# Projected keys copied straight into the stacked layout, and a second scratch place for the first 12 row maxima

## What was changed

The DRAM scratch of the keys goes, and with it its four stores and nine loads. Each group is now copied by three DMAs of 32 partitions by 4 KB, straight from `k_out_hi`/`k_out_lo` into the stack (24 in all). What waited for the stores waits for these copies: ScalarE's `split_wq(2)` for all four sets of groups, the first writer of `junk1` for sets 0 and 1. The odd ones of the first 12 rows write to `early_junk`, which lies over value tiles 6 and 7, and `junk1` is first written by row 13.

```diff
@@ -53,6 +53,7 @@
 
 V_ROWS = ((0, 0, 0), (0, 0, 0), (1, 1, 1), (1, 1, 1), (1, 1, 1), (1, 1, 1), (1, 1, 1), (1, 1, 1))
 Q2_ROWS = (3, 2)
+EARLY_ROWS = 12
 K_FIRST = 4
 
 CHAINS = [5] * (NX - 2) + [4, 3]
@@ -106,7 +107,7 @@
 
 def cross_attention(nc, xT, x_rows, ctxT, mask, maskT, wq, wk, wv, bq, bk, bv, wo, bo, gamma, beta, identity, out):
     dram = lambda name, shape: nc.dram_tensor(name, shape, F32, kind="Internal").ap()
-    q_scratch, k_scratch = dram("q_scratch", [NX, 2, P, CH]), dram("k_scratch", [2, E, L])
+    q_scratch = dram("q_scratch", [NX, 2, P, CH])
     stats_dim = nc.vector.BN_STATS_DIM
     NC = H // CH
 
@@ -143,6 +144,7 @@
         o_raw, o_n = at("o_raw", [P, CH], F32, 148), at("o_n", [P, CH], F32, 150)
 
         wk_raw, bv_r = at("wk_raw", [P, 4, E], F32, 152), at("bv_r", [P, E], F32, 154)
+        early_junk = at("early_junk", [P, L], BF16, 142)
         mask_junk = at("mask_junk", [P, CH], BF16, 155)
         junk = [at("junk0", [P, L], BF16, 152), at("junk1", [P, L], BF16, 146)]
 
@@ -204,7 +206,7 @@
         wq_hi_done, wq_lo_done, wv_hi_done, wv_lo_done = sem("wq_hi_done"), sem("wq_lo_done"), sem("wv_hi_done"), sem("wv_lo_done")
         q_projected, k_projected, v_projected = sem("q_projected"), sem("k_projected"), sem("v_projected")
         q_out1, q_out2, k_out1, k_out2, v_added = sem("q_out1"), sem("q_out2"), sem("k_out1"), sem("k_out2"), sem("v_added")
-        q_stored, k_stored, k_loaded = sem("q_stored"), sems("k_stored", 2), sems("k_loaded", 4)
+        q_stored, k_loaded = sem("q_stored"), sems("k_loaded", 4)
         bks_set, consts_set, ones_set = sem("bks_set"), sem("consts_set"), sem("ones_set")
         mask_summed, mask_met, flag_step = sem("mask_summed"), sem("mask_met"), sem("flag_step")
 
@@ -275,17 +277,10 @@
             def stack_k(i):
 
                 first, end = K_SETS[i]
-                for row, (part, out_part) in enumerate(((0, k_out_hi), (1, k_out_lo), (0, k_out_hi))):
-                    to = f32(k_stack[row * D:(row + 1) * D, first:end])
-                    if i == 0:
-                        src = f32(out_part[0:D, 0:1])
-                    else:
-                        src = k_scratch[part, first * D:end * D].rearrange("(g d) l -> d g l", d=D)
-                    sp.dma_start(to, src).then_inc(k_loaded[i], 16)
-
-            def store_k(m):
-                for part, src in enumerate((k_out_hi, k_out_lo)):
-                    sp.dma_start(k_scratch[part, m * P:(m + 1) * P], f32(src[:, m])).then_inc(k_stored[m], 16)
+                for g in range(first, end):
+                    at = g * D % P
+                    for row, part in enumerate((k_out_hi, k_out_lo, k_out_hi)):
+                        sp.dma_start(f32(k_stack[row * D:(row + 1) * D, g]), f32(part[at:at + D, g * D // P])).then_inc(k_loaded[i], 16)
 
             def store_q(m):
                 sp.wait_ge(q_out2, m + 1)
@@ -322,17 +317,13 @@
             sp.wait_ge(x_lo_done, X_PIECES)
             sp.wait_ge(k_out2, 2)
             stack_k(0)
-            store_k(0)
-            sp.wait_ge(k_out2, 4)
-            store_k(1)
             load_wq(2)
             load_mask(3)
-            sp.wait_ge(k_stored[0], 32)
             stack_k(1)
             store_q(1)
             stack_q(1)
             sp.wait_ge(wv_lo_done, 1)
-            sp.wait_ge(k_stored[1], 32)
+            sp.wait_ge(k_out2, 4)
             stack_k(2)
             stack_k(3)
             load_wq(3)
@@ -404,7 +395,8 @@
                 t, h = divmod(r, HEADS)
                 if r == 0:
                     pe.wait_ge(q_loaded[x % 3], ring(x, 3, 48))
-                    pe.wait_ge(k_loaded[K_SET_OF[x]], 48)
+                    first, end = K_SETS[K_SET_OF[x]]
+                    pe.wait_ge(k_loaded[K_SET_OF[x]], 48 * (end - first))
                     if x == 0:
                         pe.wait_ge(k_out2, 4)
                 wait(pe, q_maxed, ROWS * x + r - 1)
@@ -590,8 +582,8 @@
                 if m == 1:
                     act.wait_ge(q_projected, 1)
                 elif m == 2:
-                    for half in range(2):
-                        act.wait_ge(k_stored[half], 32)
+                    for i, (first, end) in enumerate(K_SETS):
+                        act.wait_ge(k_loaded[i], 48 * (end - first))
                 else:
                     wait(act, q_projected, m - 1)
                 nc.scalar.activation(wq_hi[wq_slot(m)][:], wq_raw[:], ACT.Copy).then_inc(wq_hi_done, 1)
@@ -805,10 +797,12 @@
                 t, h = divmod(r, HEADS)
                 if x == 0 and h == 0:
                     dve.wait_ge(mask_in[t], 16)
-                if (x, r) == (0, 1):
-                    dve.wait_ge(k_stored[0], 32)
+                early = x == 0 and r < EARLY_ROWS
+                if (x, r) == (0, EARLY_ROWS + 1):
+                    for i in range(2):
+                        dve.wait_ge(k_loaded[i], 48 * (K_SETS[i][1] - K_SETS[i][0]))
                 wait_before(dve, q_scored, ROWS * x + r + 1, seen)
-                nc.vector.tensor_tensor_reduce(out=junk[r % 2][:], in0=sc_q[r % 2][:], in1=mask_q[:, t], scale=1.0, scalar=LOWEST,
+                nc.vector.tensor_tensor_reduce(out=(early_junk if early and r % 2 else junk[r % 2])[:], in0=sc_q[r % 2][:], in1=mask_q[:, t], scale=1.0, scalar=LOWEST,
                                                op0=ALU.add, op1=ALU.max,
                                                accum_out=row_max[:, x % 2, h * TT + t:h * TT + t + 1]).then_inc(q_maxed, 1)
                 if r == ROWS - 1:
```

## The program it belongs to

```python
q = hidden @ Wq + bq;  k = ctx @ Wk + bk;  v = ctx @ Wv + bv      # k, v: 256 wide, 8 groups
scores = einsum('bkgld,bksd->bkgls', q, k) / sqrt(32) + mask
out = einsum('bkgls,bksd->bkgld', softmax(scores), v) @ Wo + bo
x = out + hidden
return (x - mean(x)) * rsqrt(var(x) + 1e-6) * gamma + beta
```

## Where the time went without the edit

| | before |
|---|---|
| median of 3 runs (lowest, highest) | 401.67 us (400.33, 428.79) |
| profiled execution: time, span of slowest core | 400.33 us, 398.5 us |
| spans of the 8 cores | 389.8 to 398.5 us |
| busy: TensorE, VectorE, GpSimd, ScalarE | 363.4, 306.6, 228.8, 196.4 us |
| chain that ended last: TensorE, DMA, VectorE, issue | 50%, 19%, 18%, 6% |
| on that chain: q_scratch<-q_out_lo, wq_raw<-wq, k_scratch<-k_out_lo | 7%, 3%, 2% |
| GB/s moved in the five slices from 40 to 90 us | 221, 241, 249, 165, 137 |
| a copy of 128 KB from k_out_hi into k_stack, issue to landing | 5.2 us |
| a ScalarE cast of query weights (wq_hi<-wq_raw, 128x1024) | 1061 ns |

### One profiled run, no edit

How to read it: one execution, slowest core, us unless ns; L and a number is a source line. 1 busy time by engine, 2 the same in 40 slices (tenths; PEclk the granted TensorE clock), 3 DMA queues, 4 the chain that set the end, 5 groups by cost and what they waited for, 6 DMA issues and landing times.

```text
span 398.5 us, 5090 instructions; the slowest of 8 cores (389.8 to 398.5 us)
## 1 busy us (share of the span) xinstructions
PE 363.4 (91%) x1826; PEld 220.4 (55%) x1826; DVE 306.6 (77%) x440; ACT 196.4 (49%) x356; POOL 228.8 (57%) x93
## 2 busy tenths in 40 slices
PE   2999969988999989999999998999699799999992
PEld 1878959864465436535544553564344243378881
DVE  2685549884879798888889886887787865994984
ACT  3666602016665646665673665467276586612000
POOL 0000600000998998899799699969938929970000
PEclk9999999999999999999999999999699899999998
DMA  7999999750510420131041013004089060000121
GB/s 178 293 294 304 221 241 249 165 137 2 134 54 0 127 62 2 51 80 56 1 132 57 1 53 80 2 2 132 2 252 323 8 213 0 2 0 2 53 105 53
DMA packets 17709, 41.06 MB, mean 103 GB/s; under 512 B 2448, under 2 KB 3984, under 8 KB 17424
## 3 DMA queue, kind: packets, MB, share of 16 engines
q1 hardware_dynamic: 17680, 40.71, 36.3%
HBM read 31.79 MB, written 8.39 MB: 101 GB/s over the span
## 4 chain that ended last, share of the span: by engine, by line
PE 50%; DMA 19%; DVE 18%; issue 6%; SPq 6%; ACT 1%; DVEq 0%; ACTq 0%
PE sc_k L464 12%; PE out_misc L475 11%; PE sc_q L412 10%; DMA q_scratch<-q_out_lo 7%; PE out_misc L378 6%; DMA ctx_raw<-ctxT 5%; DVE junk L811 4%; DMA wq_raw<-wq 3%; PE sc_q L556 3%; PE out_misc L556 3%; PE sc_k L556 3%; DMA k_scratch<-k_out_lo 2%; DMA q_stack<-q_scratch 2%; PE out_misc L489 2%; DVE wq_lo L768 2%
## 5 line engine op out<-in xcount | busy, mean ns | idle before, releaser
L742 POOL TENSOR_TENSOR probs<-probs 128x1024 f32<-128x1024 f32 x84 | 209.3, 2513 | 86.0 <-PE out_misc L475 68.8
L811 DVE CUSTOM_DVE_ANT_0 junk<-sc_q,mask_q 128x1024 bf16<-128x1024 f32 x128 | 152.6, 1220 | 42.0 <-PE sc_q L412 35.8
L669 ACT ACTIVATE probs<-sc_k 128x512 f32<-128x512 f32 x236 | 128.3, 596 | 82.1 <-PE sc_k L464 79.2
L464 PE MATMUL sc_k<-q_stack,k_stack 98*128 98x512 f32 x236 | 87.4, 445 | 3.2 <-ACT probs L669 2.7
L412 PE MATMUL sc_q<-k_stack,q_stack 96*128 96x512 f32 x256 | 76.7, 404 | 10.6 <-DVE row_max L811 7.7
L464 PEld LDWEIGHTS sc_k<-q_stack,k_stack 98*128 98x128 f32 x236 | 39.8, 191 | 75.9 <-ACT probs L669 60.4
L475 PE MATMUL out_misc<-probs,v_sb 128*32 128x512 f32 x512 | 69.9, 619 | 0.1
L412 PEld LDWEIGHTS sc_q<-k_stack,q_stack 96*128 96x128 f32 x256 | 46.7, 191 | 25.2 <-DVE row_max L811 12.4
L735 POOL MEMSET k_stack<- 2x8192 f32 x1 | 6.9, 6943 | 41.5 <-DVE wv_lo L796 41.5
L475 PEld LDWEIGHTS out_misc<-probs,v_sb 128*32 128x32 f32 x512 | 10.2, 109 | 19.8 <-issue 18.5
L854 DVE TENSOR_TENSOR probs<-probs 128x1024 f32<-128x1024 f32 x14 | 19.0, 1390 | 2.6 <-PE out_misc L475 2.6
(11 more groups left out here) (105 smaller groups left out, 486.3 us busy)
## 6 DMA issues: line engine op xcount, KB each, us to landing
q_stack<-q_scratch SPq DMA_DIRECT2D x24, 256.0 KB, 4.2
ctx_raw<-ctxT SPq DMA_DIRECT2D x16, 256.0 KB, 9.4
wq_raw<-wq SPq DMA_DIRECT2D x8, 512.0 KB, 5.6
wo_raw<-wo SPq DMA_DIRECT2D x8, 512.0 KB, 11.8
x_raw<-xT SPq DMA_DIRECT2D x4, 512.0 KB, 10.3
mask_q<-mask SPq DMA_DIRECT2D x4, 512.0 KB, 11.7
q_scratch<-q_out_hi SPq DMA_DIRECT2D x8, 256.0 KB, 2.1
q_scratch<-q_out_lo SPq DMA_DIRECT2D x8, 256.0 KB, 2.5
```

What stands on the lines that cost most here:

```text
L464: nc.tensor.matmul(k_bank(x, s, h), k_stack[0:R, x, s * P:(s + 1) * P], q_stack[x % 3][0:R, h], start=True, stop=True).then_inc(k_scored, 1)
L669: nc.scalar.activation(probs[:, s, h], k_bank(x, s, h), ACT.Exp).then_inc(exp_done, 1)
L742: nc.gpsimd.tensor_tensor(flat(to)[:, cols], flat(tile)[:, cols], flat(to)[:, cols], ALU.add).then_inc(key_added, 1)
L811: nc.vector.tensor_tensor_reduce(out=junk[r % 2][:], in0=sc_q[r % 2][:], in1=mask_q[:, t], scale=1.0, scalar=LOWEST, op0=ALU.add, op1=ALU.max,
```

## Expected

Up to about 90 us VectorE's row maxima were taken to bound the kernel. Row 6 coming 12 us later, less 2.5 us coming back, gave net 9.5 us over about 401: 410.5 us, range 404 to 416.

## Timing with the edit

The edit cost 2.5% of the run time.

| | before | after |
|---|---|---|
| median | 401.0 us (397.37 to 428.79, 4 runs) | 411.57 us (408.41 to 412.7, 4 runs) |
| profiled execution: time, span of slowest core | 400.33, 398.5 us | 411.07, 409.3 us |
| mean span of the 8 cores in it | 394.3 us | 404.25 us |

The ratio is 1.0251, with a 95% interval of 1.0148 to 1.0353: the change made the kernel about 10 us slower, and the interval leaves open whether that is more or less than 2%.

The account below looks back on a forecast made before the run.

Parts of the forecast that it names:

- The wait and what stands behind it: ScalarE's wq_hi 2 cast waits for all four key sets; VectorE's split and row 6 follow, 12 us later, near 76.8.
- When the copies land: Last key copy, behind the queries' DRAM round trip: issued near 69.5 us, landing near 74.5, about 5 us per copy.
- what the queries' round trip through DRAM gains: Vanished 4 x 512 KB key stores took some 8.6 us of transfer, so the query store should land near 62.5 us.
- 17 rows behind it shift as a whole: VectorE's row maxima behind the late row 6 all move with it, by 12 us.
- What comes back: Late load of query weight 3 and issue behind it pass before the last rows are scored, worth 2 to 3 us.
- The removed wait: VectorE's second row maximum no longer waits for the key store; first six rows finish near 60, 3.6 us earlier.
- The way in which the time would not be slower: Copies and query round trip land by 62 to 64 us, ScalarE casts about as before, 3.6 us stay: 398 us.

## Looking back

### Why the prediction was right, and where a step of it failed

**The cause, and it was forecast.** The change makes ScalarE's cast of the query weights of block 2 wait for the copies of all key sets, because its destination overlays the projected keys, and the last copies stand behind the queries' round trip through DRAM. VectorE's row maxima 6 to 22 stand behind the split that needs the cast. In the changed kernel the cast started at 70.1 us instead of 60.2, row 6 at 72.3 instead of 62.9, and the mean span grew from 394.3 to 404.3 us (means over eight cores). With this wait alone put into the kernel before, it took 419.5 us. With the cast left late and only the split moved behind row 14, the changed kernel took 398 us and the loss was gone. With the last copies issued ahead of the round trip, it took 403.7 and 406.3 us. The wait and what stands behind it were forecast rightly. That the forecast of 410.5 us came within about 1 us of the 411.57 is partly luck: three misses, told below, nearly cancel. The cast was placed 2.8 us too late, a loss of 2.7 us behind it was left out, and 1.1 us too much was given back.

**When the copies land: 3 us too late.** The prediction put the query store's landing near 62.5 us, the last copy's issue near 69.5 and the cast at about 74.5; on the slowest core they were 59.5, 68.0 and 71.7. The mis-sized term is what the queries' round trip through DRAM gains from the 2.1 MB of key stores that vanished: 8.6 us were taken off the store's landing near 71, and it came 11.6 us earlier, since the store was issued 6.3 us earlier (53.19 instead of 59.50) and landed in 6.4 us instead of 11.6. Two smaller terms were off as well: the twelve issues behind the reload took 7.7 us and not 5.6, and the last copy landed within 3.7 us and not 5 (the median of the copies of 128 KB was 4.6).

**"17 rows behind it shift as a whole": this step failed.** The prediction moved all of row maxima 6 to 22 by the same 12 us. Row 6 came 9.25 us later than before on the slowest cores, row 15 11.95 us. TensorE had stood idle for 12.3 us, its granted clock was 0.50 (1.2 GHz) from 72 to 80 us, and rows 6 to 15 took 14.8 us instead of 12.1. The prediction had the stretch bound by VectorE's row maxima alone, which leaves no place for such a loss; but in the kernel before TensorE set the pace from row 10 on (1.42 us a row), so its clock counts. In the kernel in which TensorE did needless matmuls through the wait, the clock held on two cores and these rows took 12.15 us there, 13.6 to 13.7 where it did not hold. So a stall of VectorE and TensorE together has a second price of about 2 us behind it (2.7 us on the slowest core), and it offset most of the 3 us by which the cast was placed too late. The Trainium skill's page "TensorE: Matmul & The Clock Gate", in "Part 1: The HAM clock gate", has 1.2 GHz as the clock of an idle or cold array; the 0.50 here, behind 12.3 us of idleness, agrees.

**What comes back: less than said.** The prediction gave 2 to 3 us back, since ScalarE would no longer be late with the next query weights. The first exponential was 8.7 us later against row 15's 11.95, so 3.3 us did come back there. But before, ScalarE had made up part of its lateness at once, with six exponentials without a gap from 90.71; at GpSimd's first add, near the start of the softmax rounds (99.56 before, 110.10 after), 1.4 us were left.

**The removed wait: right, and worth nothing here.** The second row maximum no longer waits for the key store. The first six rows ended 3 us earlier (60.6 instead of 63.6), where 3.6 were forecast, and then VectorE waited 12.2 us for the cast. With the odd rows on the old scratch the changed kernel took 407.7 and 409.5 us: no slower.

**The way in which the time would not be slower did not come.** The prediction's strongest such way, 398 us, needed the copies and the queries' round trip landed by 62 to 64 us. The round trip's reload was issued only at 59.55, and the last copy behind it at 67.99.

The Trainium skill's page "Perfetto Trace Analysis", section "Optimization Strategy", has one look for the gaps on the engine that limits and make what releases them come sooner. This case agrees, with an addition that the runs show: the gap was closed wholly by moving the waiting instruction (398 us), and only in part by bringing its releaser forward (403.7 to 406.3 us).

### What to carry to other kernels

When a buffer overlays another, a change that lets the old content live longer moves the wait of whoever writes the new content: find that instruction, and then all that stands behind it in program order on its engine and on the engine that it feeds. The 2.1 MB of transfers that vanished here (41.06 MB before, 38.97 after) bought at most a microsecond or so: with the split moved back, so that the new wait did no harm, the kernel took 398 us beside 399.41 for the kernel before, and the mean spans were 393.0 and 394.3. An instruction with a late input belongs as far back in its engine's order as its consumer allows; here that cost one line and gave all 10 us back.

### What the runs showed of the hardware

Direct copies inside SBUF of 32 partitions by 4 KB took mostly 0.5 to 0.7 us of SyncE's issue each, and landed in a median of 4.6 us while the DMA engines were busy. The reloads from DRAM that they replaced were fewer and larger: six of 256 KB landed in a median of 8.9 us, three of 384 KB in 11.1. TensorE's fall to half clock after a wait cost about 2 us because TensorE has no slack in this stretch. In the kernel before, at full clock, a row (its scores) and its share of the value projection took TensorE 1.42 us: scores started at 70.33, 71.75, 73.17, 74.59 and 76.01, and VectorE waited for them (start us, us, engine, line, work, [idle before <-releaser]).

```profile
73.17 0.63 PE L412 MATMUL sc_q<-k_stack,q_stack 96*128 96x512 f32 x2
...
73.99 1.23 DVE L811 CUSTOM_DVE_ANT_0 junk<-sc_q,mask_q 128x1024 bf16<-128x1024 f32 x1 [0.20 <-PE sc_q L412]
...
74.59 0.63 PE L412 MATMUL sc_q<-k_stack,q_stack 96*128 96x512 f32 x2
```

VectorE starts a row every 1.14 us where it has no wait (64.69 and 65.83), with 0.34 us for a value tile after every third. At half clock, in the changed kernel, TensorE's scores started at 75.22, 77.95 and 80.51, that is 2.73 and 2.56 us apart. So in the kernel before VectorE set the pace up to about row 9 and TensorE from row 10 on; at half clock the rows from 8 on waited for TensorE until the clock was back.
